# A quarter of the tokens goes densely through all experts, the rest stays routed

## The chip, the cores and the metric

One core of a Trainium2 chip runs the kernel. The metric is the device time of the whole program in microseconds; the median of 3 runs of the kernel before is 869.85 us (869.74 to 871.62). The core has five engines with a queue each, all in order: TensorE (matmuls), VectorE, ScalarE, GpSimd (called POOL in the rows) and SyncE (SP, which here only starts transfers). They wait for each other through semaphores. Matmul results land in PSUM; GpSimd cannot read it in this kernel and gets its data from SBUF.

## What is computed

Self-attention, cross-attention and a mixture of eight experts over 128 x 64 = 8192 tokens of 128 numbers, all in float32, each with a residual:

```python
x = x + attention(layernorm(x))
x = x + cross_attention(ctx, layernorm(x))
x = x + ffn(layernorm(x))

def ffn(x):                              # T = 8192 tokens, E = 8 experts, cap = 1024
    probs = softmax(xt @ Wg)             # [T, 8]
    top_idx = top_k(probs.T, cap)        # each expert takes its 1024 best tokens
    sel[e, top_idx[e]] = True
    tok2exp = where(assigned, argmax(where(sel, pT, -inf)), argmax(pT))
    for e in range(8):                   # each token is served by one expert
        gate = where(tok2exp == e, probs[t, tok2exp], 0)
        out += gate * (gelu(xt @ W1[e]) @ W2[e])     # W1: 128 x 256, W2: 256 x 128
```

Each token ends up with exactly one expert, and an expert may own any number of tokens.

## The kernel before

The tokens lie as 64 tiles of 128 in `x_all`, 16 blocks of 4 tiles. Three functions run one after another, each with a program for every engine.

`attention` does both attentions, paced by a schedule written out by hand. Near its start SyncE also fills the DRAM tensor `slots` with zero rows (L349): 72 x 128 records of 258 numbers (`REC`: the token's x, its normed x, its number, its gate). It also loads all expert weights into `w1` and `w2`, which stay in SBUF.

`router` has these steps:
- For each block VectorE normalises (L1250) into `xn_now` and keeps a copy in `xn` (L1254); TensorE transposes, ScalarE evacuates to `xT`, TensorE multiplies with the gate weights and turns the result back, and ScalarE keeps `logits`.
- VectorE makes the softmax `prob`; TensorE turns it into `lane` form (L1207).
- The search finds each expert's threshold (the 1024th largest probability) digit by digit: `DIGITS` = 15 rounds. In a round VectorE counts against three candidates (L1301), TensorE sums the counts (L1214), and VectorE picks the next candidates (L1311 to L1319).
- VectorE settles ties and makes `onehot`, the one expert of each token (L1325 to L1356); TensorE forms ranks and totals (L1228, L1229).
- VectorE works out `place`, the row in `slots` of each token (L1361 to L1377). Tokens of one expert lie together and each expert begins a new tile. That is why 64 tiles of tokens need up to 71, so `ROUTED` = 72.
- For each of 64 tiles ScalarE copies x and xn into one of 8 `record` buffers (`move`, L1150), VectorE adds place, number and gate (`name`, L1385 to L1387), and GpSimd scatters the 128 records to `slots` with an indirect DMA (`store`, L1101). Buffer u is free once its store has landed (`s_stored`).

`experts` takes the 72 slot tiles in order, with 8 record buffers. SyncE loads a tile (L1468), TensorE transposes (L1497), multiplies with W1 (L1504) and W2 (L1513) of the tile's expert, ScalarE does the Gelu (L1543) and copies the expert's W1 to a fixed place (L1553), VectorE copies W2 (L1595), evacuates the transpose (L1577) and adds gate x result to x (L1584), and GpSimd scatters the 128 rows to `out` (L1481). Rows of empty slots carry a token number out of bounds and are dropped.

GpSimd has one queue for all stores and scatters. The loops over tiles are hardware loops (`Fori`) with 8 tiles a turn.

Of the kernel before, what the change touches and what calls it, by code (L numbers as in the profile page):

```python
# [6 lines left out]
ACT = mybir.ActivationFunctionType  # L7
# [8 lines left out]
P = 128  # L16
# [18 lines left out]
ROUTED = -(-(TILES + EXPERTS - 1) // 8) * 8  # L35
# [14 lines left out]
C_TOKEN = C_RUN + EXPERTS * TILES  # L50
# [6 lines left out]
def constants():  # L57
# [18 lines left out]
    c[:, C_RUN:C_TOKEN] = np.tile(np.arange(TILES) > 0, EXPERTS)[None, :]  # L76
# [859 lines left out]
def router(nc, a, x_all, cst, sh):  # L936
# [3 lines left out]
    with ctx:  # L940
# [10 lines left out]
        LO = TILES // HI  # L951
        w_g = sb("w_g", [P, E])
# [7 lines left out]
        xn = sb("r_xn", [P, TILES, D])  # L960
# [35 lines left out]
        total = sb("total", [P, E, TILES])  # L996
        runs = sb("runs", [P, E, TILES])
        excl = sb("excl", [P, E, TILES])
# [6 lines left out]
        place3 = sb("place3", [P, E, TILES])  # L1005
        place2 = sb("place2", [P, TILES, E])
        place1 = sb("place1", [P, TILES, E])
        place = sb("place", [P, TILES])
        place_i = sb("place_i", [P, TILES], I32)
# [7 lines left out]
        slot_of = [sb(f"slot_of{i}", [P, 1], I32) for i in range(ROUND)]  # L1017

        xT_ps = [pb(f"xT_ps{i}", [P, BLOCK, P]) for i in range(2)]
        logit_ps = [pb(f"logit_ps{i}", [P, BLOCK, E]) for i in range(2)]  # L1020
# [5 lines left out]

        ident = cst[:, C_IDENT:C_IDENT + P]
        same = cst[:, C_SAME:C_SAME + P]

        s_w = sem("r_w")  # L1030
# [43 lines left out]
        def stored(n, u):  # L1074

            return (n - u) * (16 // ROUND) + 16
# [3 lines left out]
        @block.sync  # L1080
        def _(sp):
            sp.dma_start(w_g[:, :], a["L0_ffn_Wg"]).then_inc(s_w, 16)


        @block.gpsimd
        def _(pool):
# [8 lines left out]

            def store(n, u):
# [4 lines left out]
                pool.indirect_dma_start(a["slots"], bass.IndirectOffsetOnAxis(ap=slot_of[u][:, :].bitcast(U32), axis=0),  # L1101
                                        record[u][:, :], None).then_inc(s_stored[u], 16)

            for u in range(ROUND):
                store(u, u)
            with pool.Fori(1, TILES // ROUND) as i:
                for u in range(ROUND):
                    store(i * ROUND + u, u)
            for u in range(ROUND):
                pool.wait_ge(s_stored[u], 16 * (TILES // ROUND))  # L1110

        @block.scalar
        def _(act):
            def evacuate(b, par):
                act.wait_ge(s_xT, b + 1)
                after(act, s_row, b - 1)
                act.activation(xT[par][:, :, :], xT_ps[par][:, :, :], ACT.Copy).then_inc(s_xTe, 1)
# [27 lines left out]
            def move(n, u, again):  # L1145

                if again:
                    act.wait_ge(s_stored[u], stored(n, u) - 16)
# [510 lines left out]
```

## Time and profile before

| | |
|---|---|
| median of 3 runs | 869.85 us (869.74 to 871.62) |
| profiled execution | 868.04 us |
| its span, first to last instruction | 866.2 us |
| PE / PEld busy | 71% / 53% |
| DVE busy | 75% |
| ACT busy | 58% |
| POOL busy | 65% |
| mean granted TensorE clock | 0.876 |

The span is what the rows count in; 1.84 us lie around it. The shares are averages over stages with different owners: until 556 us nearly all engines work, and behind that they take turns. In the rows PE is TensorE's matmuls, PEld its weight loads, PEclk the granted clock (1.00 is 2.4 GHz, 0.50 is 1.2 GHz), and x8 counts the instructions of a merged piece; a float32 matmul is two such instructions. A wait is given as idle time before an instruction with what released it; "issue" means that nothing that the profile shows was waited for.

### The profile page before, as it was taken

The page shows a single profiled execution, that of the slowest core. Times are in us where ns is not written, and L with a number is a line of the kernel's source. Part 1 is how long each engine was busy: PE and PEld are TensorE (multiplying, and loading weights), DVE is VectorE, ACT ScalarE, POOL GpSimd, SP SyncE. Part 2 cuts the span into 40 slices and gives each one's busy share as a digit, 9 for nine tenths or more (in the row PEclk, how much of TensorE's full clock was granted, in tenths as well). Part 3 has the DMA queues.
Part 4 walks back from the last instruction along what each step waited for, and adds up shares of the span by engine and source line. Part 5 has one row for each costly group of instructions (what it writes and reads, how often), then busy time and mean ns, then how long its engine had stood idle before and what let it go on. Part 6 is the DMA issues. An engine that isn't in the chain of part 4 may idle for free. (4 is left out here: it accounts for less than half of the span.)

```text
span 866.2 us, 34355 instructions
## 1 busy us (share of the span) xinstructions
PE 616.4 (71%) x13101; PEld 462.5 (53%) x13101; DVE 648.0 (75%) x1776; ACT 506.1 (58%) x1049; POOL 562.5 (65%) x548
## 2 busy tenths in 40 slices
PE   7778999999988889889989988693011000099991
PEld 3556767767666666666766766441010000088980
DVE  6668888899988889899999988786986222167761
ACT  4546777778777777787877877363000344166550
POOL 5827888888888778878878876200001777447774
PEclk9879999999999999999999999797555555589996
DMA  8961000000000100010000300000000222255550
GB/s 232 319 174 31 2 0 0 0 0 0 0 2 17 28 19 17 14 26 15 14 26 15 93 18 3 2 1 0 0 0 6 104 104 105 72 152 162 161 142 21
DMA packets 50487, 45.41 MB, mean 52 GB/s; under 512 B 13209, under 2 KB 45411, under 8 KB 50428
## 3 DMA queue, kind: packets, MB, share of 16 engines
q1 hardware_dynamic: 45052, 31.94, 13.7%
q0 software_dynamic: 5376, 12.66, 4.2%
q8 instruction: 39, 0.64, 0.3%
q14 instruction: 20, 0.16, 0.1%
HBM read 22.41 MB, written 22.68 MB: 52 GB/s over the span
## 5 line engine op out<-in xcount | busy, mean ns | idle before, releaser
L899 POOL TENSOR_TENSOR logit<-logit,top 128x1024 f32<-128x1024 f32 x128 | 243.7, 1904 | 35.2 <-DVE top L743 35.1
L622 ACT ACTIVATE probT<-probT_ps 128x512 f32<-128x512 f32 x256 | 139.3, 595 | 94.7 <-PE probT_ps L464 93.8
L743 DVE TENSOR_REDUCE top<-logit 128x16 f32<-128x1024 f32 x128 | 156.0, 1219 | 3.3
L464 PE MATMUL probT_ps<-cst,logit 128*128 128x128 f32 x1024 | 141.3, 282 | 9.4 <-ACT logit L617 8.4
L1101 POOL DMA_INDIRECT slots<-record,slot_of x64 | 61.7, 964 | 129.1 <-DVE record L1387 109.9
L617 ACT ACTIVATE logit<-logit 128x1024 f32<-128x1024 f32 x128 | 135.8, 1061 | 1.2 <-POOL logit L899 1.2
L464 PEld LDWEIGHTS probT_ps<-cst,logit 128*128 128x128 f32 x1024 | 112.7, 143 | 42.8 <-issue 34.9
L477 PEld LDWEIGHTS out_ps<-v_bd,probT 128*32 128x32 f32 x8192 | 83.4, 110 | 63.3 <-issue 44.5
L477 PE MATMUL out_ps<-v_bd,probT 128*32 128x18 f32 x8192 | 96.8, 187 | 21.0 <-issue 10.0
L1481 POOL DMA_INDIRECT out<-res,token x72 | 71.0, 986 | 38.0 <-DVE res L1584 19.4
L1497 PE MATMUL f_xT_ps<-cst,f_record 128*128 128x128 f32 x72 | 22.1, 306 | 102.3 <-DMA f_record<-slots 101.6
L869 POOL TENSOR_SCALAR k_bd<-k_sb,cst 128x512 f32<-128x512 f32 x128 | 86.5, 695 | 2.3 <-issue 0.9
L1150 ACT ACTIVATE record<-x_all 128x128 f32 (+1 forms) x64 | 19.7, 307 | 116.1 <-DMA slots<-record,slot_of 116.1
L451 PE MATMUL score_ps<-k_bd,q_sb 32*64 32x256 f32 x2048 | 77.4, 394 | 13.0 <-issue 9.1
L738 DVE TENSOR_TENSOR logit<-score_ps,cst 128x1024 f32<-128x1024 f32 x64 | 77.8, 1215 | 10.9 <-PE score_ps L451 10.8
L888 POOL TENSOR_TENSOR x_all<-x_all,b_out 128x512 f32 (+1 forms) x32 | 40.9, 1278 | 64.7 <-DVE xn L697 64.7
L738 DVE TENSOR_TENSOR logit<-score_ps,mbias 128x1024 f32<-128x1024 f32 x64 | 77.6, 1212 | 3.1 <-PE score_ps L451 2.2
L1497 PEld LDWEIGHTS f_xT_ps<-cst,f_record 128*128 128x128 f32 x72 | 10.5, 145 | 107.8 <-DMA f_record<-slots 106.9
L411 PE MATMUL front_ps<-xT,w_in 128*128 128x512 f32 x94 | 51.7, 632 | 16.3 <-ACT cT L575 13.0
L451 PEld LDWEIGHTS score_ps<-k_bd,q_sb 32*64 32x64 f32 x2048 | 45.2, 133 | 22.1 <-issue 16.1
L612 ACT ACTIVATE v_bd<-front_ps 64x256 f32<-64x256 f32 x124 | 49.5, 399 | 1.6 <-PE front_ps L435 0.5
L747 DVE RECIPROCAL rden<-out_ps 128x32 f32<-128x32 f32 x64 | 22.9, 358 | 34.9 <-PE out_ps L477 34.8
(206 smaller groups left out, 1171.8 us busy)
## 6 DMA issues: line engine op xcount, KB each, us to landing
slots<-empty SPq DMA_DIRECT2D x1, 9288.0 KB, 38.4
f_record<-slots SPq DMA_DIRECT2D x72, 129.0 KB
ctx_in<-in_ctx SPq DMA_DIRECT2D x16, 256.0 KB, 2.6
w<-in_L_ffn_W SPq DMA_DIRECT2D x16, 128.0 KB, 2.5
out<-res,token POOLq DMA_INDIRECT x72, 2.3
slots<-record,slot_of POOLq DMA_INDIRECT x64, 2.5
cst<-in_cst SPq DMA_DIRECT2D x1, 924.0 KB, 7.8
x_all<-in_x SPq DMA_DIRECT2D x2, 256.0 KB, 3.5
```

What stands on the lines that cost most here:

```text
L411: pe.matmul(out, w_in[:, att, i, :], src[:, :, :].rearrange("d t c -> d (t c)"), start=True, stop=True).then_inc(signal, 1)
L451: mm = pe.matmul(score_ps[64 * s:64 * s + 64, g, t, :, :], q_sb[par][CG * g:CG * g + CG, 2 * h + t, 64 * s:64 * s + 64], k_bd[par][CG * g: ...
L464: mm = pe.transpose(probT_ps[:, m, :], logit[2 * w + t][:, 2 * m:2 * m + 2, :], ident)
L477: mm = pe.matmul(o_ps[CG * g:CG * g + CG, t, m, :], probT[t][:, m, CG * g:CG * g + CG], v_bd[par][:, 2 * (2 * h + t) + g // 2, m], start=T ...
L617: act.activation(logit[2 * w + t][:, :, :], logit[2 * w + t][:, :, :], ACT.Exp).then_inc(s_prob, 1)
L622: act.activation(probT[t][:, 4 * half:4 * half + 4, :], probT_ps[:, 4 * half:4 * half + 4, :], ACT.Copy).then_inc(s_pTe, 1)
L738: dve.tensor_tensor(logit[2 * w + t][:, :, :].rearrange("p (g h) k -> p g h k", g=4), score_ps[:, :, t, :, :], bias.unsqueeze(1).unsqueeze ...
L743: dve.tensor_reduce(top[2 * w + t][:, :], logit[2 * w + t][:, :, :], AX.X, ALU.max).then_inc(s_top, 1)
L869: ins = pool.tensor_scalar(k_bd[par][:, :, h, :], k_sb[:, :].rearrange("p (t k) -> p t k", k=SEQ), cst[:, C_HEAD + h:C_HEAD + h + 1], 1.0, ...
L899: pool.tensor_tensor(logit[2 * w + t][:, :, :], logit[2 * w + t][:, :, :], top[2 * w + t][:, :].unsqueeze(2).to_broadcast([P, HEADS, SEQ]) ...
L1101: pool.indirect_dma_start(a["slots"], bass.IndirectOffsetOnAxis(ap=slot_of[u][:, :].bitcast(U32), axis=0), record[u][:, :], None).then_inc ...
L1481: pool.indirect_dma_start(a["out"], bass.IndirectOffsetOnAxis(ap=token[u][:, :].bitcast(U32), axis=0), res[u][:, :], None, bounds_check=TO ...
```

## The change

Tile 0 of each block, 16 tiles in all (`DENSE`), is no longer routed. It still takes part in the selection, since the thresholds depend on all tokens, but its tokens go through all eight experts, and the eight results are added with gate x onehot as weight, so seven of the eight count zero. The other 48 tiles (`PLACED`) are stored, sorted and served as before; `ROUTED` is 56.

- The dense work is cut into 32 groups of 4 tiles x 1 expert. `up(g)` is two matmuls of 512 columns, ScalarE does two Gelus, and `down(g)` is eight matmuls of 128. TensorE issues an `up` or a `down` behind each count matmul of the search (`up(1)` to `up(8)`, `down(0)` to `down(6)`), some more before the rank matmul, and groups 9 to 31 behind it. ScalarE keeps the results of the first 16 groups (`keep_y`), since VectorE is still busy with the search; VectorE adds the groups after it has named the first 8 records.
- ScalarE's moves stand between the Gelus, three behind each from group 13 on. VectorE's names stand between its adds.
- GpSimd copies the transposed tile 0 of each block to `dense_xT` during the projection.
- SyncE writes the dense rows to `out`, four tiles in each of four DMAs.
- `slot_of` is gone: a store takes its places straight from `place_i`.
- In `experts` all 56 record tiles and all results have room of their own: the first 8 tiles are loaded one by one, the rest in six DMAs of 8 tiles, with no wait between. Scatters don't free anything. All loops over tiles are unrolled, in the router's stores too.

```diff
-ROUTED = -(-(TILES + EXPERTS - 1) // 8) * 8
+DENSE = BLOCKS
+PLACED = TILES - DENSE
+ROUTED = -(-(PLACED + EXPERTS - 1) // 8) * 8
...
+        GROUPS = DENSE // BLOCK * E
+        KEPT = GROUPS // 2
+        FIRST_MOVE = 13
...
+        def quarter(g):
+            return g // E, g % E
...
         def _(sp):
             sp.dma_start(w_g[:, :], a["L0_ffn_Wg"]).then_inc(s_w, 16)
+            for q in range(DENSE // BLOCK):
+                sp.wait_ge(s_added, E * (q + 1))
+                sp.dma_start(rows[:, q * BLOCK:q * BLOCK + BLOCK, 0, :],
+                             x_rows[:, q * BLOCK:q * BLOCK + BLOCK, 0, :]).then_inc(s_dense_out, 16)
+            sp.wait_ge(s_dense_out, 16 * (DENSE // BLOCK))
...
+            for b in range(BLOCKS):
+                pool.wait_ge(s_xTe, b + 1)
+                pool.tensor_copy(dense_xT[:, b, :], xT[b % 2][:, 0, :]).then_inc(s_dense_x, 1)
...
+            for n in range(PLACED):
+                store(n, n % ROUND)
...
+            def move(n, u):
+
+                after(act, s_stored[u], stored(n, u))
+                h, l = n // LO + 1, n % LO
+                act.activation(record[u][:, 0:D], x_all[:, l * HI + h, :], ACT.Copy)
+                act.activation(record[u][:, R_NORM:R_NORM + D], xn[:, l, h - 1, :], ACT.Copy).then_inc(s_moved, 1)
+
+            def gelu(g):
+
+                after(act, s_down, g - 1)
+                for c in range(FF // P):
+                    act.wait_ge(s_up, g * (FF // P) + c + 1)
+                    act.activation(dense_hT[g % 2][:, c, :], xT_ps[c][:, :, :].rearrange("p t c -> p (t c)"),
+                                   ACT.Gelu).then_inc(s_gelu, 1)
+
+            def keep_y(g):
+
+                q, e = quarter(g)
+                act.wait_ge(s_down, g + 1)
+                act.activation(dense_y[:, q * BLOCK:q * BLOCK + BLOCK, e, :], logit_ps[g % 2][:, :, :],
+                               ACT.Copy).then_inc(s_y_kept, 1)
+
+            for n in range(ROUND):
+                move(n, n)
+            moved = ROUND
+            for g in range(GROUPS):
+                gelu(g)
+                if 1 <= g <= KEPT:
+                    keep_y(g - 1)
+                if g >= FIRST_MOVE:
+                    for n in range(moved, min(moved + 3, PLACED)):
+                        move(n, n % ROUND)
+                    moved = min(moved + 3, PLACED)
+            for n in range(moved, PLACED):
+                move(n, n % ROUND)
...
+            def up(g):
+
+                q, e = quarter(g)
+                for c in range(FF // P):
+                    after(pe, s_gelu, (g - 1) * (FF // P) + c + 1)
+                    pe.matmul(xT_ps[c][:, :, :].rearrange("p t c -> p (t c)"), w1[:, e * (FF // P) + c, :],
+                              dense_xT[:, q * BLOCK:q * BLOCK + BLOCK, :].rearrange("d t c -> d (t c)"),
+                              start=True, stop=True).then_inc(s_up, 1)
+
+            def down(g):
+
+                q, e = quarter(g)
+                pe.wait_ge(s_gelu, (g + 1) * (FF // P))
+                if g - 2 < KEPT:
+                    after(pe, s_y_kept, g - 1)
+                else:
+                    pe.wait_ge(s_added, g - 1)
+                for t in range(BLOCK):
+                    for c in range(FF // P):
+                        mm = pe.matmul(logit_ps[g % 2][:, t, :], dense_hT[g % 2][:, c, t * P:t * P + P],
+                                       w2[:, e * (FF // P) + c, :], start=(c == 0), stop=(c == FF // P - 1))
+                mm.then_inc(s_down, 1)
+
+            pe.wait_ge(s_dense_x, BLOCKS)
+            pe.wait_ge(s_xTe, BLOCKS)
+            up(0)
             pe.wait_ge(s_prob, 1)
...
             for n in range(DIGITS):
                 pe.wait_ge(s_cnt, n + 1)
                 pe.matmul(count_ps[:, 0:3], same_half[:, :], count[:, :], start=True, stop=True).then_inc(s_tot, 1)
+                if n % 2 == 0:
+                    up(n // 2 + 1)
+                else:
+                    down(n // 2)
...
+            down(7)
             pe.wait_ge(s_chosen, 1)
...
+            up(9)
+            down(8)
+            up(10)
 
             pe.wait_ge(s_onehot, 1)
...
+            for g in range(9, GROUPS - 2):
+                down(g)
+                up(g + 2)
+            down(GROUPS - 2)
+            down(GROUPS - 1)
...
+            def add(g):
+
+                q, e = quarter(g)
+                if g < KEPT:
+                    dve.wait_ge(s_y_kept, g + 1)
+                else:
+                    dve.wait_ge(s_down, g + 1)
+                if e:
+                    dve.wait_ge(s_added, g)
+                for t in range(BLOCK):
+                    x = x_all[:, (q * BLOCK + t) * HI, :]
+                    y = dense_y[:, q * BLOCK + t, e, :] if g < KEPT else logit_ps[g % 2][:, t, :]
+                    ins = dve.scalar_tensor_tensor(out=x, in0=y, scalar=dense_gate[:, q * BLOCK + t, e:e + 1], in1=x,
+                                                   op0=ALU.mult, op1=ALU.add)
+                ins.then_inc(s_added, 1)
+
+            for n in range(ROUND):
+                name(n, n)
...
+            named = ROUND
+            for g in range(GROUPS):
+                until = min(PLACED, max(ROUND + g + 1, 3 * (g - FIRST_MOVE) + ROUND + 2))
+                for n in range(named, until):
+                    name(n, n % ROUND)
+                named = max(named, until)
+                add(g)
...
-            for u in range(ROUND):
-                load(u, u)
-            with sp.Fori(1, ROUNDS) as i:
-                for u in range(ROUND):
-                    load(i * ROUND + u, u)
+            for n in range(ROUND):
+                sp.dma_start(record[:, n, :], a["slots"][n * P:(n + 1) * P, :]).then_inc(s_one[n], 16)
+            for i in range(1, ROUNDS):
+                sp.dma_start(record[:, i * ROUND:(i + 1) * ROUND, :],
+                             a["slots"][i * ROUND * P:(i + 1) * ROUND * P, :].rearrange("(t p) r -> p t r", p=P)
+                             ).then_inc(s_eight[i], 16)
...
-                dve.tensor_copy(token[u][:, :], record[u][:, R_TOKEN:R_TOKEN + 1].bitcast(I32))
```

## Rows read from the trace of the kernel before

**Rows 1.** Timeline of TensorE in the router: start us, us, engine line op
```profile
596.04 1.12 PE L1207 MATMUL lane_ps<-cst,prob 128*128 128x128 f32 x4 [4.43 <-DVE prob L1283]
...
600.15 0.16 PE L1214 MATMUL count_ps<-count,same_half 128*128 128x3 f16 x1 [3.00 <-DVE flags L1301]
...
641.50 0.18 PE L1214 MATMUL count_ps<-count,same_half 128*128 128x3 f16 x1 [2.77 <-DVE flags L1301]
...
656.15 2.08 PE L1228 MATMUL rank_ps<-onehot,cst 128*128 128x512 f32 x2 [6.81 <-DVE onehot L1356]
658.02 1.92 PE L1229 MATMUL total_ps<-onehot,cst 128*128 128x512 f32 x2
```

**Rows 2.** Timeline of VectorE behind the search
```profile
655.40 0.69 DVE L1356 TENSOR_TENSOR onehot<-hit,first 128x512 f32<-128x512 f32 x1
...
660.70 1.22 DVE L1362 TENSOR_TENSOR_SCAN runs<-cst,total 128x512 f32<-128x512 f32 x1
...
667.25 0.19 DVE L1377 CAST place_i<-place 128x64 int32<-128x64 f32 x1
```

**Rows 3.** Timeline of GpSimd: first and last of 64 stores and 72 scatters
```profile
668.72 1.24 POOL L1101 DMA_INDIRECT slots<-record,slot_of  x1 [109.89 <-DVE record L1387]
...
748.67 0.96 POOL L1101 DMA_INDIRECT slots<-record,slot_of  x1 [0.30 <-DMA slots<-record,slot_of]
766.01 0.99 POOL L1481 DMA_INDIRECT out<-res,token  x1 [16.38 <-DVE res L1584]
...
857.70 0.98 POOL L1481 DMA_INDIRECT out<-res,token  x1 [0.30 <-issue]
```

**Rows 4.** Timeline of SyncE where the experts' stage begins
```profile
757.07 27.62 SPq L1468 DMA_DIRECT2D f_record<-slots  x25
```

**Rows 5.** Page: span, and TensorE's granted clock in 40 equal slices
```profile
span 866.2 us, 34355 instructions
...
PEclk9879999999999999999999999797555555589996
```

**Rows 6.** Waits from 690 us on: engine line waited for: total, times, longest
```profile
POOL out L1481 <- DVE res L1584: 19.4, 11, 16.4
```

**Rows 7.** Timeline of TensorE near the start, at full clock
```profile
10.78 1.02 PE L411 MATMUL probT_ps<-xT,w_in 128*128 128x512 f32 x2
11.64 1.05 PE L507 MATMUL probT_ps<-w_in,xT 128*128 128x128 f32 x8
```

**Rows 8.** Groups by line: xcount | busy us, mean ns | idle before, releaser
```profile
L622 ACT ACTIVATE probT<-probT_ps 128x512 f32<-128x512 f32 x256 | 139.3, 595 | 94.7 <-PE probT_ps L464 93.8
...
L1543 ACT ACTIVATE hT<-h_ps 128x256 f32<-128x256 f32 x72 | 27.6, 384 | 31.9 <-PE h_ps L1504 30.0 <-issue 1.6
```

**Rows 9.** Timelines of VectorE (62 us) and ScalarE (671 us)
```profile
62.11 1.13 DVE L697 SCALAR_TENSOR_TENSOR xn<-x_all,mv,rstd 128x128 f32<-128x128 f32 x4
...
671.70 0.31 ACT L1150 ACTIVATE record<-x_all 128x128 f32 x1 [74.56 <-DMA slots<-record,slot_of]
```

**Rows 10.** Stretches: from:to us, engines' busy us (x instructions), PEclk, DMA share, GB/s
```profile
64.00:66.00 2.00, 1.15 (x65) 0.96 (x66) 1.97 (x4) 0.12 (x1) 2.00 (x2) 1.00 0.40 117
551.00:553.00 2.00, 0.88 (x39) 0.54 (x28) 0.78 (x2) 0.00 (x0) 0.00 (x0) 0.97 0.00 0
553.00:555.00 2.00, 1.39 (x5) 0.93 (x4) 0.00 (x0) 0.38 (x1) 0.00 (x0) 0.50 0.00 0
```

**Rows 11.** DMA issues: out<-in engine op xcount, KB each, us to landing
```profile
slots<-empty SPq DMA_DIRECT2D x1, 9288.0 KB, 38.4
...
ctx_in<-in_ctx SPq DMA_DIRECT2D x16, 256.0 KB, 2.6
```

**Rows 12.** Stretch in which TensorE stands still, at the end of the fill
```profile
50.96:55.59 4.63, 0.01 (x1) 0.01 (x1) 0.21 (x1) 1.06 (x2) 1.90 (x1) 0.89 0.98 279
```

**Rows 13.** Timeline of TensorE in the fill: the two stops
```profile
43.35 0.69 PE L451 MATMUL score_ps<-k_bd,q_sb 32*64 32x256 f32 x14 [3.70 <-issue]
...
55.59 0.93 PE L477 MATMUL out_ps<-v_bd,probT 128*32 128x18 f32 x50 [4.63 <-issue]
```

More of the change, by code:

```diff
@@ L1143, in _ @@
             act.wait_ge(s_kept, BLOCKS)
-            def move(n, u, again):
-                if again:
-                    act.wait_ge(s_stored[u], stored(n, u) - 16)
-                for at, rows in ((0, x_all), (R_NORM, xn)):
-                    ins = act.activation(record[u][:, at:at + D], rows[:, bass.ds(n, 1), :].rearrange("p o d -> p (o d)"),
-                                         ACT.Copy)
-                ins.then_inc(s_moved, 1)
-            for u in range(ROUND):
-                move(u, u, False)
-            with act.Fori(1, TILES // ROUND) as i:
-                for u in range(ROUND):
-                    move(i * ROUND + u, u, True)
+            def move(n, u):
[27 more added lines that the diff above has]
+                move(n, n % ROUND)
         @block.tensor
@@ L1378, in _ @@
             dve.wait_ge(s_place, 2)
-            def name(i, n, u, again):
-                if again:
-                    dve.wait_ge(s_stored[u], stored(n, u) - 16)
-                at = bass.ds(i * (ROUND // HI) + (u % HI) * LO + u // HI, 1)
-                dve.tensor_copy(slot_of[u][:, :], place_i[:, at])
-                dve.tensor_copy(record[u][:, R_TOKEN:R_TOKEN + 1].bitcast(I32), token_i[:, at])
-                dve.tensor_copy(record[u][:, R_GATE:R_GATE + 1], gate[:, at]).then_inc(s_places, 1)
@@ L1389, in _, with name @@
-            for u in range(ROUND):
-                name(0, u, u, False)
-            with dve.Fori(1, TILES // ROUND) as i:
-                for u in range(ROUND):
-                    name(i, i * ROUND + u, u, True)
+            def name(n, u):
+                after(dve, s_stored[u], stored(n, u))
+                at = DENSE + n
+                dve.tensor_copy(record[u][:, R_TOKEN:R_TOKEN + 1].bitcast(I32), token_i[:, at:at + 1])
+                dve.tensor_copy(record[u][:, R_GATE:R_GATE + 1], gate[:, at:at + 1]).then_inc(s_places, 1)
@@ L1396, in _ @@
+            for n in range(named, PLACED):
+                name(n, n % ROUND)
             link(dve.tensor_tensor(owner[:, :, :], last_tile[:, :].unsqueeze(1).to_broadcast([P, ROUTED, E]),
@@ L1458, in expert, with arrived @@
             return (packed >> (BITS * u)) & (EXPERTS - 1)
[L1460 to L1462 removed]
+        def arrived(n):
+            return s_one[n] if n < ROUND else s_eight[n // ROUND]
         @block.sync
         def _(sp):
[L1466 to L1474 removed]
+            for n in range(ROUND):
[4 more added lines that the diff above has]
+                             ).then_inc(s_eight[i], 16)
         @block.gpsimd
@@ L1527, in _ @@
             turn(1, 1)
[L1528 to L1534 removed]
+            for n in range(ROUTED):
+                tile(n, n % ROUND, n < 2, n >= ROUTED - 2)
             down(ROUTED - 2, ROUND - 2)
```

154 lines of the change are left out of this document (68 added, 86 removed).

## The prediction

> **What bounds the kernel now.** I read the page first (slices, clock), then the timeline of each engine from 556 us on, then the waits, and last the first 60 us. Attention fills the first 556 us, and the diff touches nothing in it except the size of one background transfer. The rest is a chain of stages, and each has one owner. After the router's projection TensorE idles 4.43 us before it turns the probabilities at 596.04. The search is VectorE's: 15 rounds, the count matmuls start at 600.15 and 641.50, so 2.954 us a round, in which TensorE works 0.18 us and then idles 2.77 [rows 1]. The placing arithmetic ends at 667.4 [rows 2]. Then GpSimd stores 64 tiles, first issue 668.72, last 748.67: 79.95/63 = 1.27 us each [rows 3]. Its tail (end of issuing, landing, closing the queue) lasts until SyncE loads the first record at 757.07, 8.4 us after the last issue [rows 3, 4]. Then GpSimd scatters 72 tiles, 766.01 to 857.70: 91.69/71 = 1.291 us each, and the span ends 8.5 us after the last issue [rows 3, 5]. GpSimd waited for results 19.4 us in all, of which 16.4 was the one wait for the first tile, so the experts' stage goes at the pace of the scatters and not of the matmuls [rows 6]. From the first load on that is 8.94 + 71 x 1.291 + 8.5 = 109.1 us, and 757.07 + 109.1 = 866.2, the span.
>
> **The change, part by part.**
>
> **Experts' stage, 16 tiles fewer.** 16 x 1.291 = 20.7 us less. First-tile latency (8.94) and tail (8.5) stay; the loads are issued in the same order for the first eight tiles. Scatters no longer need a free result buffer, but they hardly waited for one. The stage becomes 8.94 + 55 x 1.291 + 8.5 = 88.4 us. The removed token copy (0.15 us on VectorE) and the removed loops lie under the scatters: nothing. TensorE, ScalarE and VectorE each take less than 1.29 us a tile already, since GpSimd rarely waited [rows 6].
>
> **Dense work: its price.** A 512-column f32 matmul at full clock is two instructions, and starts 10.78 and 11.64 are one matmul apart: 0.86 us. Eight instructions of 128 columns last 1.05, so 0.11 us each once the last one's latency of about 0.15 is off [rows 7]. So `up` (2 matmuls of 512) costs 1.72, `down` (8 matmuls of 128, 16 instructions) 1.78, and 32 groups 112 us. At the lower level (1.2 GHz) one 512-column matmul is 658.02 - 656.15 = 1.87 us [rows 1], so about double. ScalarE pays 2 Gelu of 512 columns (a 256-column one is 0.384, a 512-column copy 0.595: I take 0.6 each) and for 16 groups a 0.6 copy [rows 8]. VectorE pays 4 multiply-adds a group: 4 of that size and from SBUF cost 1.13 [rows 9]; I take 1.25 with the wait.
>
> **What the search hides.** One `up` or `down` (1.75) stands behind each count matmul, against 2.95 us a round: hidden at full clock, with 1 us idle left. `up(0)` runs before the probabilities are ready. Round one is the exception: after `up(0)` TensorE idles until 596.04 and again until 600.15, so `up(1)` runs at the lower level and lasts 3.4 instead of 1.7; count 1 waits behind it: +0.7. Does the clock stay up with a gap of 1 us in every round? TensorE was granted 1.00 through 64 to 66 us with 1.15 of 2 us busy; at 553 to 555 it was granted 0.50, behind 551 to 553 with 0.88 busy [rows 10]. The rounds (1.9 of 2.95 busy) look more like the first; I take full clock. The other bound is every round at 3.6 us, +10; a few fallen rounds give +1 to +3. Against it the four transposes (1.12) and small count matmuls get shorter: -0.7. Groups 7 to 10's blocks (`down(7)` 1.8; `up(9)`, `down(8)`, `up(10)` 5.2 us) fit in VectorE's stretches before `onehot` at 655.40 + 0.69. So `onehot` is ready at 656.2, no change. The rank and total matmuls (3.8 us at the lower level) take 1.8: -2.0. The placing arithmetic shrinks by a quarter in width: seven operations of 0.69 to 1.22 on 512 columns [rows 2] lose 0.13 to 0.27 each, -1.2. The first store moves from 668.7 to 665.7.
>
> **Stores.** 48 instead of 64: the last issue at 665.7 + 47 x 1.27 = 725.4, with the tail 733.8. That would be 23.3 us sooner than before, if stores set the end. They don't.
>
> **The dense tail sets the end of the router.** From 658.1 TensorE still has 23 `down` and 21 `up`: 23 x 1.78 + 21 x 1.72 = 77.1 us, to 735.2. Three in-order queues can hold it up. ScalarE: from group 13 on each Gelu is followed by three `move`s that wait for stores eight tiles back; a stored tile is seen 671.70 - 668.72 = 2.98 us after its issue [rows 3, 9]. The three advance at 3.81 us against 3.50 for a group on TensorE: 14 groups could cost 4.3 us. GpSimd's store is in turn behind these moves, but has eight buffers (10 us) of slack. VectorE: `name(8)` waits for the first store, seen at 668.7, and stands ahead of `add(0)`. An add with its name costs 1.5 us, so `add(16)`, which `down(18)` waits for, ends at 668.7 + 17 x 1.5 = 694.2. TensorE would be there at 658.1 + 9 x 3.50 = 689.6: +4.6. The two delays overlap, since both come before group 27: I take 4.6 and not their sum. TensorE ends at 739.8, the last add 1.4 later, and the last dense output DMA (256 KB, issue 0.4, landing 2.6 like `ctx_in` [rows 11]) at 744.2; GpSimd's tail is over by then. First record load at 744.5: 12.6 us earlier than 757.07. The 16 GpSimd copies of a transposed tile during the projection gate ScalarE two blocks later, and GpSimd has nothing else there: nothing.
>
> **Slot fill.** The fill of `slots` drops from 9288 to 7224 KB. It lands 38.4 us after its issue [rows 11], and near its end, with the DMA share at 0.98 and 279 GB/s, TensorE stands still for 4.63 us, put down to issue and to no semaphore: I read it as instructions that came late. The clock falls behind that [rows 12, 13]. 2064 KB less at 279 GB/s end the fill 7.6 us sooner, before that stall. Gain 4.63 plus a little for the clock: 4.9. Ends: 0 (the stall moves and stays as long) and 8 (stall and all of the slow stretch).
> The Trainium skill speaks against this gain: "Runtime: NRT & Kernel Launch", section Instruction fetch mechanics, calls the crossing of an instruction block mostly hidden, and "DMA: Bandwidth & Descriptors", section Queues, rings and completion order, lets each DMA engine take turns between queues. By these the fill couldn't starve the fetch and the gain would be 0; the trace's idle 4.63 us disagrees, as far as "issue" can be read as a fetch.
>
> **Sum.** Span 866.2 - 12.6 (router ends sooner) - 20.7 (fewer scatters) - 4.9 (fill) = 828.0. The profiled run took 868.04, 1.84 over its span, and the median of the runs is 1.8 over the profiled run: 828.0 + 1.84 + 1.8 = 831.6.
>
> **The rivals.**
> (a) The fill's stall stays. For it: an earlier stop of 3.70 us in the same fill survives anyway [rows 13], and what is late may depend on where code blocks fall. Against it: the stall lies at the fill's end. All else as above: 836.5. It is the result that the two pages named above would give.
> (b) The record burst starves the experts' stage. 7.2 MB of records are now asked for at once, some 27 us at the fill's 279 GB/s, and the code is unrolled, so TensorE must fetch more of it just then. Two or three stops of 4.6 us, of which GpSimd's slower pace (TensorE needs about 1.0 us a tile) swallows a part: +4 to +9, taken as 7: 838.6. Against it: in the profile the same traffic, spread over the stage, hardly made a scatter wait [rows 6].
> (c) Slower: TensorE's clock stays at the lower level through the dense work. The search's rounds become 3.6 us (+10), `up` and `down` behind it overrun by 3, and the 77.1 us become 154 (+77): 831.6 + 10 + 3 + 2 + 77 = 924. It decides from the point where the router's end passes 757.07 + 20.7 + 4.9 = 782.7, 38 us later than forecast, that is when half of the dense tail runs at 1.2 GHz. Against it: in the projection and in the experts' stage TensorE is as busy as it would be here and was granted 0.9 or more [rows 5].
> (d) The dense tail is hidden better: no wait at `down(18)` and none for moves, 827; or worse, both delays in full, 836. These belong to the forecast's width.
>
> **How the numbers follow.** Forecast with (d): 0.66; (a) 0.14; (b) 0.12; (c) 0.04; a further 0.04 for something that none of these names, with either sign. The range goes from 821 (fill 8 us, tail hidden, short first tile) to 844 ((b) with both delays); a and b lie in it, c outside. A difference of 0.2% (1.7 us) is about what can be told from none. Faster 0.95, same 0.01, slower 0.04.
>
> **What would show it.** Rounds stay at 2.95 us but for the first; first store near 661 (665.7 less the fill's 4.9), stores 1.27 us apart without gaps; `down(18)` waits for VectorE; TensorE ends about 10 us after the last store's issue; the first record load follows the last dense output and not GpSimd's tail, near 739.6; 56 scatters at 1.29. TensorE idle for "issue" at 50 us should be gone. Wrong would be: gaps between stores that wait for ScalarE, a granted clock of 0.5 after 605, or scatters waiting for results.

## The result and the profile after

The changed kernel takes 828.06 us (median of 4 runs, 825.72 to 828.70) against 869.80 (869.34 to 871.62): ratio 0.9515, 95% interval 0.9493 to 0.9538. The profiled execution took 828.70, its span 826.9. The forecast was 831.6, from 821 to 844.

The page after: the span, the engines, TensorE's granted clock in 40 slices, and two of the DMA issues (KB each, us to landing).

```profile
span 826.9 us, 33966 instructions
...
PE 703.6 (85%) x13597; PEld 522.2 (63%) x13597; DVE 649.9 (79%) x1688; ACT 529.0 (64%) x1064; POOL 537.7 (65%) x532
...
PEclk9889999999999999999999999988989999999995
...
slots<-empty SPq DMA_DIRECT2D x1, 7224.0 KB, 30.5
...
out<-x_all SPq DMA_DIRECT2D x4, 256.0 KB, 2.3
```

The seven slices at 0.5 in [rows 5] are gone; the one slice at 0.5 that is left is the last, in which TensorE has nothing to do. Now TensorE's timeline through the search, against [rows 1].

```profile
595.11 0.66 PE L1283 MATMUL lane_ps<-cst,prob 128*128 128x128 f32 x4 [2.52 <-DVE prob L1374]
599.02 0.16 PE L1291 MATMUL count_ps<-count,same_half 128*128 128x3 f16 x1 [3.26 <-DVE flags L1392]
599.05 3.76 PE L1260 MATMUL xT_ps<-dense_xT,w 128*128 128x512 f32 x4
602.61 0.21 PE L1291 MATMUL count_ps<-count,same_half 128*128 128x3 f16 x1
...
640.96 0.18 PE L1291 MATMUL count_ps<-count,same_half 128*128 128x3 f16 x1 [0.82 <-DVE flags L1392]
...
654.59 0.91 PE L1313 MATMUL rank_ps<-onehot,cst 128*128 128x384 f32 x2 [1.59 <-DVE onehot L1447]
655.34 0.81 PE L1314 MATMUL total_ps<-onehot,cst 128*128 128x384 f32 x2
```

`up(1)` (L1260) runs at the lower level (granted clock 0.50 from 599 to 603 us): 3.76 us for what takes 1.88 later. It holds the second count 3.59 us behind the first; the other 13 rounds are (640.96 - 602.61)/13 = 2.95 us with a block of dense work in each. The rank matmul takes 0.91 us, for 384 columns at full clock, where [rows 1] have 2.08 for 512.

GpSimd's timeline: the first and the last store, the first and the last scatter, against [rows 3].

```profile
663.69 1.24 POOL L1132 DMA_INDIRECT slots<-record,place_i  x1 [75.42 <-DVE record L1476]
...
723.65 0.96 POOL L1132 DMA_INDIRECT slots<-record,place_i  x1 [0.31 <-DMA slots<-record,place_i]
748.20 0.99 POOL L1589 DMA_INDIRECT out<-res,f_record  x1 [23.59 <-DVE res L1674]
...
819.39 0.98 POOL L1589 DMA_INDIRECT out<-res,f_record  x1 [0.30 <-issue]
```

48 stores at 59.96/47 = 1.28 us, 56 scatters at 71.19/55 = 1.29. SyncE's timeline shows who ends the router: the record loads (L1579) follow the dense outputs (L1107; the last is issued at 677.78 + 59.11 - 0.37 = 736.52), 15.9 us behind the last store, where [rows 3, 4] have 8.4.

```profile
677.78 59.11 SPq L1107 DMA_DIRECT2D out<-x_all  x4
739.53 3.67 SPq L1579 DMA_DIRECT2D f_record<-slots  x8
743.23 13.02 SPq L1581 DMA_DIRECT2D f_record<-slots  x6
```

VectorE's `name(8)`, `add(0)` behind it, `add(15)`, `add(16)` and `add(31)`, and TensorE's `down(18)` and last two blocks:

```profile
667.70 0.15 DVE L1475 COPY record<-token_i 128x1 int32<-128x1 int32 x1 [3.88 <-DMA slots<-record,place_i]
667.77 0.14 DVE L1476 COPY record<-gate 128x1 f32<-128x1 f32 x1
667.83 1.13 DVE L1490 SCALAR_TENSOR_TENSOR x_all<-dense_y,dense_gate,x_all 128x128 f32<-128x128 f32 x4
...
686.58 1.16 DVE L1490 SCALAR_TENSOR_TENSOR x_all<-dense_y,dense_gate,x_all 128x128 f32<-128x128 f32 x4
...
687.78 1.11 DVE L1490 SCALAR_TENSOR_TENSOR x_all<-logit_ps,dense_gate,x_all 128x128 f32<-128x128 f32 x4
...
735.37 1.13 DVE L1490 SCALAR_TENSOR_TENSOR x_all<-logit_ps,dense_gate,x_all 128x128 f32<-128x128 f32 x4 [0.66 <-PE logit_ps L1274]
```

```profile
689.04 2.02 PE L1274 MATMUL logit_ps<-w,dense_hT 128*128 128x128 f32 x16 [1.36 <-DVE x_all L1490]
...
731.60 3.73 PE L1274 MATMUL logit_ps<-w,dense_hT 128*128 128x128 f32 x32
```

And the two stops of [rows 13] while the slots are filled:

```profile
43.15 0.68 PE L453 MATMUL score_ps<-k_bd,q_sb 32*64 32x256 f32 x14 [3.15 <-issue]
52.10 0.62 PE L479 MATMUL out_ps<-v_bd,probT 128*32 128x18 f32 x50 [1.34 <-issue]
```

### The profile page after: what moved, and what is told of

It reads as the page before. It is cut to its first block and busy times, and to the rows that moved or that the text cites. A ratio compares the mean times of both kernels' runs of the same rounds, so it can differ in the third digit from the quotient of the medians.

```text
span 826.9 us, 33966 instructions
## 1 busy us (share of the span) xinstructions
PE 703.6 (85%) x13597; PEld 522.2 (63%) x13597; DVE 649.9 (79%) x1688; ACT 529.0 (64%) x1064; POOL 537.7 (65%) x532
## 5 line engine op out<-in xcount | busy, mean ns | idle before, releaser
L745 DVE TENSOR_REDUCE top<-logit 128x16 f32<-128x1024 f32 x128 | 156.0, 1218 | 3.3
L479 PEld LDWEIGHTS out_ps<-v_bd,probT 128*32 128x32 f32 x8192 | 83.5, 110 | 64.5 <-issue 47.3
L479 PE MATMUL out_ps<-v_bd,probT 128*32 128x18 f32 x8192 | 96.9, 187 | 21.6 <-issue 8.9
L1132 POOL DMA_INDIRECT slots<-record,place_i x48 | 46.6, 970 | 89.8 <-DVE record L1476 78.8
L453 PE MATMUL score_ps<-k_bd,q_sb 32*64 32x256 f32 x2048 | 76.0, 390 | 12.4 <-issue 8.5
L1589 POOL DMA_INDIRECT out<-res,f_record x56 | 55.4, 990 | 40.4 <-DVE res L1674 27.6
L1274 PEld LDWEIGHTS logit_ps<-w,dense_hT 128*128 128x128 f32 x512 | 61.9, 193 | 13.0 <-issue 12.8
L1274 PE MATMUL logit_ps<-w,dense_hT 128*128 128x128 f32 x512 | 63.4, 278 | 1.4 <-DVE x_all L1490 1.4
L1260 PE MATMUL xT_ps<-dense_xT,w 128*128 128x512 f32 x128 | 63.0, 615 | 0.0
L1186 ACT ACTIVATE dense_hT<-xT_ps 128x512 f32<-128x512 f32 x64 | 36.3, 591 | 27.4 <-PE xT_ps L1260 27.4
## 6 DMA issues: line engine op xcount, KB each, us to landing
slots<-empty SPq DMA_DIRECT2D x1, 7224.0 KB, 30.5
```

The lines of the kernel that those rows point to most:

```text
L453: mm = pe.matmul(score_ps[64 * s:64 * s + 64, g, t, :, :], q_sb[par][CG * g:CG * g + CG, 2 * h + t, 64 * s:64 * s + 64], k_bd[par][CG * g: ...
L479: mm = pe.matmul(o_ps[CG * g:CG * g + CG, t, m, :], probT[t][:, m, CG * g:CG * g + CG], v_bd[par][:, 2 * (2 * h + t) + g // 2, m], start=T ...
L745: dve.tensor_reduce(top[2 * w + t][:, :], logit[2 * w + t][:, :, :], AX.X, ALU.max).then_inc(s_top, 1)
L1260: pe.matmul(xT_ps[c][:, :, :].rearrange("p t c -> p (t c)"), w1[:, e * (FF // P) + c, :], dense_xT[:, q * BLOCK:q * BLOCK + BLOCK, :].rear ...
L1274: mm = pe.matmul(logit_ps[g % 2][:, t, :], dense_hT[g % 2][:, c, t * P:t * P + P], w2[:, e * (FF // P) + c, :], start=(c == 0), stop=(c == ...
L1589: pool.indirect_dma_start(a["out"], bass.IndirectOffsetOnAxis(ap=record[:, n, R_TOKEN:R_TOKEN + 1].bitcast(U32), axis=0), res[:, n, :], No ...
```

## Experiments

In what follows a block is one `up` or one `down` (1.75 us at full clock) and a half block is half of its matmuls. The lead of a kernel is how much earlier than the kernel before it reaches a point; its tail is the work that is left behind a given point.

Two readings of the traces had to be tested. The lead at the first count is only 600.15 - 599.02 = 1.1 us, not 4.9: is the fill worth 1 or 5 us? And the router's end stands 15.9 us behind the last store: is it the dense tail alone that is paid there, and what was the search's cover worth?

### The fill: its size, its place, and the yardstick

`after_again` is the changed kernel. The other two:

```diff
 fill_9288
-  empty[:, :].unsqueeze(1).to_broadcast([P, ROUTED, REC])
+  empty[:, :].unsqueeze(1).to_broadcast([P, ROUTED + 16, REC])
 fill_late: no fill ahead of the loops; in load(c), c >= 2, behind the mask's load
+  sp.dma_start(a["slots"][bass.ds((c - 2) * 4 * P, 4 * P), :]...,
+               empty[:, :].unsqueeze(1).to_broadcast([P, 4, REC])).then_inc(s_slots, 16)
```

> The changed kernel once more, as the yardstick for its three neighbours on the same chip: 828 us, 826 to 829 as in its first four times. Nothing hangs on it but the differences.

> The changed kernel, but its slots and the fill of them keep the old size, 9288 KB instead of 7224 KB. The prediction took the whole shorter stop at 52 us to reach the end (4.9 us), so by it this kernel takes 833 us. The rival reads the two traces: the lead of 3.8 us at 250 us has shrunk to 1.1 us when the search begins, since the cross-attention stage waits on transfers and on code and gives it back; then this kernel takes 829 us (+1.1), and its second stop at about 52 us is 4.6 us long again, as before.

> The changed kernel, but the fill of 7224 KB isn't issued in one piece ahead of the self-attention loop; it goes out in 14 pieces of 516 KB, one behind each mask load of the cross-attention loop. If a stop at the start were lost time to the end, both stops (3.15 and 1.34 us) go and the kernel takes 824 us (-4). If what is won there is given back in the cross-attention stage, the two stops go and the router starts at most 1 us earlier: 827 us. If the pieces collide with the loads of context and mask that they stand beside, it is slower than 828 us, at most by 14 x 2 us. In each case TensorE has no wait of over 1 us at issue between 40 and 56 us.

Measured: `after_again` 827.57 us (ratio to before 0.9523, 0.951 to 0.9536), `fill_9288` 830.43 (0.9554, 0.9536 to 0.9572), `fill_late` 822.07 (0.9453, 0.9434 to 0.9472). So the size is worth 2.9 us and the place another 5.5. By the intervals each of these differences is good to about 2 us: the size lies between the two theories (833 and 829 us) and decides against neither with certainty, and the place may be worth just the 4.5 us of the two stops. TensorE's timeline of `fill_9288` has the second stop back, 5.20 us long; the one of `fill_late` has none over 1 us:

```profile
41.96 1.15 PE L453 MATMUL score_ps<-k_bd,q_sb 32*64 32x256 f32 x14 [3.15 <-issue]
...
55.60 0.93 PE L479 MATMUL out_ps<-v_bd,probT 128*32 128x18 f32 x50 [5.20 <-issue]
```

```profile
46.13 0.62 PE L479 MATMUL out_ps<-v_bd,probT 128*32 128x18 f32 x50 [0.86 <-issue]
```

How much of that reaches the router was read from the starts of VectorE's 128 maximum reductions (L743 before, L745 after), as differences to the kernel before at five of its times:

```
us (before)           45     81    243    345    540
after               -0.2   -3.5   -3.6   -2.4   -1.3
after_again         -0.1   -3.3   -4.0   -3.7   -2.7
fill_9288           -0.9    0.0   -0.5   -0.2   +0.4
fill_late           -4.5   -8.4   -8.3   -8.2   -7.1
8 runs, one fill of 7224 KB, mean   -4.1 at 81, -2.8 at 540 (from +0.1 to -6.3)
4 runs, fill in pieces, mean        -9.2 at 81, -7.3 at 540 (from -6.9 to -8.0)
```

The mean lead at 81 us is near the forecast (4.1 for 4.9), against one profile of the kernel before. Behind 243 us executions of the same code lose between 0 and 4 us of it; the first profile lost 2.3, which made me take the gain for 1.1. At 540 us `fill_9288` stands 3.2 us behind the mean of the eight (+0.4 against -2.8), which agrees with the 2.9. The eight are executions of seven programs with the same attention code on at least three chips; what part of the scatter is the chip's or the program's isn't separated. The waits for issue in the cross-attention loop are a part of the loss: at L479 near 268, 286 and 304 us they were 1.17, 1.46 and 1.49 us in the first profile of the changed kernel and 0.90, 0.91 and 0.94 in `after_again`. What decides their length wasn't tried. The pieces (3.4 us to landing each) did no harm that the kernel's time shows; no kernel without a fill was run, so their own price isn't known.

The Trainium skill ("Runtime: NRT & Kernel Launch", Instruction fetch mechanics) calls the crossing of an instruction block mostly hidden. Here the stop near 50 us lasts 0.86 us in `fill_late`, 0.86 to 1.94 in the eight executions with 7224 KB, and 4.63 (before) and 5.20 (`fill_9288`) with 9288. The stop near 43 us is 3.15 us in all nine executions of the changed code with the fill in one piece, and gone in `fill_late`. So the long stops go with the fill; a wait of under 1 us is there with the fill elsewhere too.

That "issue" is a wait for code was a reading in the prediction; the DMA packets in the traces bear it out. These are the DMA queues (packets, MB, share of 16 engines) while TensorE stands still in [rows 12]:

```profile
q1 hardware_dynamic: 1246, 1.28, 96.6%
q8 instruction: 1, 0.02, 1.6%
```

The one packet of the queue `instruction` is 16 KB; it starts at 53.16 us, lands at 54.32, and TensorE goes on at 55.59. In the profile after it lands at 50.80 and TensorE goes on at 52.10, in `fill_9288` at 54.19 and 55.60, in `fill_late` at 44.71 and 46.13. Of 24 waits for issue of 0.8 us or more in `before`, `after` and `fill_late`, 21 end 1.2 to 1.6 us behind such a landing. The packet itself takes 1.0 to 1.2 us at each of these four stops, with the fill beside it or not; what differs is when it starts (9.0 us behind the one before it in the profile after, 12.4 in the kernel before, 7.4 in `fill_late`). Why it starts later beside a large fill isn't shown.

### The experts' stage of the kernel before

```diff
-  record = sb("f_record", [P, ROUTED, REC]); res = sb("res", [P, ROUTED, D]); 56 tiles written out
+  record, token, res: 8 buffers each; loads as buffers come free; Fori over rounds of 8
```

> The changed kernel with the experts' stage of the kernel before: eight record buffers and eight result buffers, loads one by one as buffers come free, loops of eight tiles instead of 56 written out, for the same 56 tiles. The prediction put residence and the written-out loop at nothing: 828 us, within 1 us. A rival: the shorter tail behind the last scatter (7.5 against 8.5 us) and the shorter start (8.67 against 8.94) come from them, then 829.3 us. The other rival, that the burst of record loads and the long code starve the stage: then this kernel is faster than the changed one by over 1 us.

Measured 826.78 us (0.951, 0.9493 to 0.9526), 0.8 below its yardstick and within the intervals: residence and written-out loops in the experts' stage are worth less than the 2 us that these runs can tell apart. Its GpSimd timeline:

```profile
749.61 0.99 POOL L1594 DMA_INDIRECT out<-res,token  x1 [24.23 <-DVE res L1697]
...
820.67 0.98 POOL L1594 DMA_INDIRECT out<-res,token  x1 [0.30 <-issue]
```

With its first load at 740.41 the first scatter comes 9.2 us later (after: 748.20 - 739.53 = 8.7), the 56 take 71.06 (71.19), and the span of 827.9 ends 7.2 later (826.9 - 819.39 = 7.5). So the shorter tail (8.5 before) doesn't come from the new form of the stage, and the burst of record loads holds up no scatter.

### Dense work left out, and moved behind the rank

```diff
 dense24
-  GROUPS = DENSE // BLOCK * E; KEPT = GROUPS // 2
+  GROUPS = 24; KEPT = 16            (and SyncE writes 3 of 4 dense outputs)
 dense_behind
-  up(0) ahead of the lanes; up or down in each round; down(7); up(9), down(8), up(10)
-  for g in range(9, GROUPS - 2):
+  up(0); up(1)
+  for g in range(GROUPS - 2):       (all behind rank and total)
-  FIRST_MOVE = 13
+  FIRST_MOVE = 0                    (dense_behind2: 3)
```

> The changed kernel without the last 8 of the 32 dense groups: the last four dense tiles are left out of the output. Theory: TensorE ends 28 us earlier, but GpSimd's stores and the wait for them end the router at 731.8 instead of 739.5: 820.5 us (-7), a quarter of what the work left out takes. Rival: the dense work alone sets the end, 800 us (-28). Rival: the dense work stands hidden behind the stores altogether, 828 us.

> The changed kernel with all 64 blocks of the dense work behind the rank and total; nothing of it between the search rounds or between the choice and the one-hot, ScalarE's moves from group 0 on. Theory: the 20 blocks that were hidden come out in full: 20 x 1.75 = 35 us, less the 0.65 us of the first round and 1.4 + 1.7 us of waits: 859 us (+31). The time between counts without them is 2.94 us and the clock of TensorE in the search is low again. Rival: VectorE's adds or the stores set the pace of the tail, not TensorE; then +20 or less.

> The changed kernel with all dense work behind the rank, as in the run before it of that name, but ScalarE's moves start with group 3, so that its queue doesn't stand before the first store has landed (8.08 us of TensorE's wait there). Theory: 20 hidden blocks at 1.75 us, and two to three blocks at the low clock, since TensorE comes out of the search at it: 864 us (+36), 10 less than its predecessor. Without anything hidden in the search the change would thus give back all but some 5 us of its gain. Rival: the wait was not ScalarE's order; then 874 again.

`dense24`: 818.12 us (0.94, 0.9376 to 0.9425), 2.4 under the theory; both rivals (800 and 828) are out. TensorE's dense work ends 27 us sooner, the kernel only 9.5. The last store is at 724.84 and SyncE's first load follows 7.33 us later:

```profile
709.59 0.37 SPq L1107 DMA_DIRECT2D out<-x_all  x1
732.17 3.80 SPq L1579 DMA_DIRECT2D f_record<-slots  x8
```

In the changed kernel that would be 723.65 + 7.3 = 731.0, and the load is at 739.53. So by the two profiles 8.5 us of the dense tail are paid (9.5 by the times, with the same scatter as above); whatever lies under that is covered by the stores.

`dense_behind`: 874.59 us (1.0054, 1.0035 to 1.0074), 15.6 over the theory: a miss, and by my own edit. TensorE's timeline points at most of it: ScalarE's `move(8)` stood ahead of the second group's Gelu and waited for the first store. TensorE waited 8.08 us and fell to the lower level again.

```profile
655.98 4.28 PE L1260 MATMUL xT_ps<-dense_xT,w 128*128 128x512 f32 x8
660.10 1.95 PE L1274 MATMUL logit_ps<-w,dense_hT 128*128 128x128 f32 x16
670.12 3.78 PE L1260 MATMUL xT_ps<-dense_xT,w 128*128 128x512 f32 x4 [8.08 <-ACT dense_hT L1186]
```

`dense_behind2`, with the moves from group 3 on: 864.90 us (0.9933, 0.9908 to 0.9958), 9.7 less than that and 0.9 over the theory. So the wait was ScalarE's order. The cover of the search and of the choice behind it is worth 864.9 - 827.6 = 37 of the change's 42 us, 35 of it for the 20 blocks, and a place in one in-order queue can cost 10. The stretch from 600 to 640 us (busy us of PE, PEld, DVE, ACT, POOL, then PEclk, DMA share, GB/s) of `dense_behind2`, and the one of the changed kernel from 606 to 640:

```profile
600.00:640.00 40.00, 3.01 (x15) 1.85 (x15) 37.44 (x146) 0.00 (x0) 0.00 (x0) 0.50 0.00 0
```

```profile
606.00:640.00 34.00, 24.16 (x131) 15.42 (x129) 32.30 (x126) 10.15 (x17) 0.00 (x0) 1.00 0.00 1
```

The lower level costs the search nothing: rounds are 2.95 us in both, since VectorE sets them. It costs whatever comes behind it: in `dense_behind2` rank and total take 654.83 - 652.11 = 2.72 us up to `up(0)` instead of 655.99 - 654.59 = 1.40, and `up(0)` and `up(1)` together 5.13 instead of 3.4.

### Twice the price of a block, and two blocks in a round

```diff
 dense_double: in up and down
-  each matmul once
+  each matmul twice (down: the whole pair of passes, start=(c == 0) again)
 four_halves: on top of ahead2_fill_late below
-  dense(2 if n in (0, DIGITS - 1) else 3)
+  dense(2 if n in (0, DIGITS - 1) else 4)
```

> The changed kernel with each dense matmul issued twice, so that a block costs 3.5 us, what the prediction's rival of a low clock made of it. Theory: rounds of 3.54 us instead of 2.95 (14 x 0.6 = 8.6), the choice chain 6.6 us longer, 44 blocks behind the rank at 3.5 us (+77): the router ends 90 us later, 918 us, slower than the kernel before by 48 us. Rival: a block's second pass is overlapped with the first and costs less than 1.75 us; then below 900.

> The kernel beside this one, but four half blocks (two blocks, 3.50 us) in each of the 13 full search rounds instead of three (2.63 us). Theory: a round lasts as long as the longer of VectorE's chain (2.95 us) and TensorE's queue (3.50 us and the count), so rounds of 3.54 us: the last count 13 x 0.59 = 7.7 us later, and since the stores set the router's end, nothing of it comes back: 819 us. Rival: the counts pass, rounds stay 2.95 us, and the time stays 811.

`dense_double`: 918.71 us (two runs; 1.0552, 1.0511 to 1.0594), as expected and slower than before by 49. That is 91 us over the changed kernel, where the prediction's rival (c) had added 92 for a clock that stays low (924). It shows what blocks of twice the length cost; the blocks ran at full clock here (0.971 on average), so it says nothing on whether the clock would stay low. `four_halves`: 821.42 us (0.943, 0.9406 to 0.9454), 9.2 over its neighbour of 812.26, 2.4 over the theory. Its TensorE shows no idle time in the full rounds, and such a round is 3.61 us, 3.50 of dense work and 0.11 for the count (0.04 forecast):

```profile
611.02 0.17 PE L1310 MATMUL count_ps<-count,same_half 128*128 128x3 f16 x1
611.05 1.96 PE L1265 MATMUL xT_ps<-dense_xT,w 128*128 128x512 f32 x4
612.85 1.95 PE L1280 MATMUL logit_ps<-w,dense_hT 128*128 128x128 f32 x16
614.63 0.17 PE L1310 MATMUL count_ps<-count,same_half 128*128 128x3 f16 x1
```

### A better order

If 8.5 us of the dense tail are paid and a round has 1 us of TensorE left, more of the work belongs into the rounds.

```diff
+  up(1)                                   behind the lane transposes
-  up(n // 2 + 1) or down(n // 2)          one block in a round
+  dense(3 if n < DIGITS - 1 else 2)       the next three half blocks of the row
+                                          down(0), up(2), down(1), up(3), ...
-  down(7); up(9), down(8), up(10)         between the last count and the rank
+  dense(1), dense(2); dense(7)
-  KEPT = 16; FIRST_MOVE = 13
+  KEPT = 24 (dense_y used as a ring of 16 groups); FIRST_MOVE = 19
+  gelu(0) ahead of the first eight moves; add(0) to add(2) ahead of name(8);
+  moves and names paced anew (11 moves in 4 groups instead of 12)
 ahead2_fill_late, besides
+  dense(2) in the first round; one half moved ahead of the wait for the scan; FIRST_MOVE = 18
```

> The changed kernel with the same work in another order: the second block of the dense work in front of the first search round, three half blocks in each round instead of two, seven instead of six between the choice and the one-hot, GELU of group 0 ahead of the first eight moves, sums of 24 groups instead of 16 carried out of PSUM by ScalarE, three adds in VectorE's wait for the first store. Theory: the dense tail is all that stands behind GpSimd's own tail, so 9 more blocks of 1.75 us ahead of the rank end TensorE's dense work near 717 us, the router then ends with GpSimd (last store 723.7 + 8.1 = 731.8, less 0.6 for a full first round), the first record load starts at 732 instead of 739.5, and the kernel takes 820 us (-7.5). Rounds stay 2.95 us. Rival: the third half block delays each count, rounds of 3.1 us or more put back 2 us and more: 822 us or over. Rival: VectorE or ScalarE can't keep the pace of the stores (gaps over 1.4 us between stores), then 823 to 828.

> The order of the kernel before this one and the fill in 14 pieces in the cross-attention loop. The two savings lie in different stages and should add: 822.1 - 7.5 = 814.5 us. If the record loads or stores meet the late fill, or the lead is given back before the router, 817 or over.

> The kernel with the new order and the late fill, with three places mended that its trace shows: two half blocks in the first round (its four and a half at the low clock held the second count back to 4.72 us after the first), one half block moved to where TensorE waits for the scan (it had delayed the count of ties by 0.9 us), and ScalarE's moves from group 18 instead of 19 (they left gaps of 2.64 and 2.2 us between stores). Theory: 0.9 + 2.2 us and up to 1.1 of the first round: 811.4 us, from 810.5 to 812.5. Rival: the router's end isn't set by the stores any more; then 814.5, no change.

Measured: `dense_ahead` 820.73 us (0.9444, 0.9419 to 0.9468), `ahead_fill_late` 814.49 (0.9364, 0.9345 to 0.9383), `ahead2_fill_late` 812.26 (0.9322, 0.93 to 0.9344). The first two are on the theory; the third is 0.9 above its 811.4 and within its range; which of its three repairs paid isn't separated. The new order is worth 827.6 - 820.7 = 6.8 us. A round of `dense_ahead` holds 1.5 blocks, the profile shows no idle time of TensorE in it, and it still takes 2.95 us:

```profile
602.46 0.18 PE L1310 MATMUL count_ps<-count,same_half 128*128 128x3 f16 x1
602.50 1.96 PE L1265 MATMUL xT_ps<-dense_xT,w 128*128 128x512 f32 x4
604.30 1.05 PE L1280 MATMUL logit_ps<-w,dense_hT 128*128 128x128 f32 x8
605.41 0.18 PE L1310 MATMUL count_ps<-count,same_half 128*128 128x3 f16 x1
```

Two faults of `dense_ahead` were read from its own trace (GpSimd, store 8) and from that of `ahead_fill_late` (TensorE, first round at the lower level):

```profile
673.28 0.95 POOL L1132 DMA_INDIRECT slots<-record,place_i  x1 [1.66 <-ACT record L1179]
```

```profile
592.89 0.16 PE L1310 MATMUL count_ps<-count,same_half 128*128 128x3 f16 x1 [0.53 <-DVE flags L1403]
592.91 3.76 PE L1280 MATMUL logit_ps<-w,dense_hT 128*128 128x128 f32 x16
596.47 1.30 PE L1265 MATMUL xT_ps<-dense_xT,w 128*128 128x512 f32 x2
597.61 0.17 PE L1310 MATMUL count_ps<-count,same_half 128*128 128x3 f16 x1
```

The gaps in the stores are gone in `ahead2_fill_late`, and its first record load waits for GpSimd's stores again: 724.65, 6.92 us behind the last store at 717.73.

```profile
657.48 1.24 POOL L1132 DMA_INDIRECT slots<-record,place_i  x1 [74.81 <-DVE record L1487]
...
717.73 0.96 POOL L1132 DMA_INDIRECT slots<-record,place_i  x1 [0.30 <-DMA slots<-record,place_i]
```

This kernel is 6.8% under the kernel before, and 15.3 us under `after_again`.

## Why the prediction was right

The mechanism was: experts' stage shorter by its scatters, the router ended by the dense tail, the search as cover. All three hold. The time was 3.5 us too high: 1.1 in the span (828.0 for 826.9), and 2.4 since the prediction put the median 1.8 over the profiled run and it came 0.6 under it; which side it falls on is chance. Under the 1.1 lie larger errors of opposite sign (in us, from the two profiles):

| step | forecast | measured |
|---|---|---|
| Slot fill, lead at the first count | 4.9 | 1.1 in this profile; 2.9 by `fill_9288` |
| First count to TensorE's start on the tail | 58.0 | 57.0 |
| TensorE's tail | 77.1 + 4.6 = 81.7 | 79.3 |
| its end to the first record load | 4.7 | 4.2 |
| experts' stage | 88.4 | 87.4 |

So it was luck that the first record load fell on 739.53 us for a forecast of 739.6: the lead was 3.8 us short in this profile, and the terms between were 3.9 us too long.

**Experts' stage, 16 tiles fewer.** Right: 55 x 1.294 between the scatters; only the tail was 7.5 instead of 8.5, which `experts_before` (7.2) shows to be no effect of the new form.

**Dense price.** Right: a group takes 3.50 us on the trace.

**What the search hides.** Right: rounds of 2.95, the first +0.64 for +0.7, the clock at 1.00 behind it. The cover was worth 37 us (`dense_behind2`). The prediction saw the 1 us left in each round and made nothing of it; `dense_ahead` put half a block there.

**Onehot, rank and total, placing.** The first store follows the first count by 64.7 us instead of 68.6: -3.9 for -3.0 in all. The chain from the last count to `onehot` took 13.6 instead of 14.6; the prediction had only 0.7 for all shorter transposes and small matmuls, and set it against the first round. The step to the scan is 2.4 shorter, not 2.0. (The recorded terms, -2.0 and -1.2, move the first store to 665.5 and not to the 665.7 that is written; the sum would shift by 0.2 us.)

**The dense tail sets the end.** Right in kind: 8.5 us behind GpSimd's own tail (`dense24`). The wait at `down(18)` was there and was mis-sized: 1.36 us, not 4.6. A name and an add take 1.20 us (687.78 - 686.58) to 1.27 together and not 1.5: VectorE's two narrow copies start 0.07 us apart although each is shown as 0.14, and the next copy starts 1.05 us after an add of four operations that is shown as 1.13 and was taken as 1.25. The first store was seen later than forecast, 667.70 - 663.69 = 4.0 us behind its issue and not 2.98, which took a part of this back. ScalarE's moves cost TensorE 0.2 us twice instead of up to 4.3.

**Slot fill.** The step that failed in size: taken as 4.9, it is 2.9 by `fill_9288`, give or take 2. The fill did land 7.9 us sooner (38.4 and 30.5 us). The stop shrank (4.63 to 1.34, up to 1.94 in other executions), but it didn't vanish, and up to 4 us of a lead are lost again before the router. Rival (a), the stall stays as long, is wrong: the stop did shorten, and the size is worth something.

**Rival (b)** is wrong: behind the first, no scatter starts more than 0.3 us after the end of the one before it, and the looped stage with eight buffers is neither slower nor faster. **Rival (c)** didn't happen: the granted clock is 1.00 from 606 us to the end of the dense work. **Rival (d)**, the tail hidden better, is what happened in part.

**The signs.** The rounds, the stores 1.27 us apart without gaps, `down(18)` waiting for VectorE, the record load behind the dense output and the scatters at 1.29 came as said. The first store came at 663.69 and not near 661, since the lead was short. TensorE was still idle for issue at 50 us. Its end was put "about 10 us" behind the last store, but the prediction's own numbers give 739.8 - 725.4 = 14.4 us: the 10 leaves out the wait of 4.6. Measured are 735.3 - 723.65 = 11.7.

## What to carry to other kernels

Where one engine runs a chain of small steps, another engine's queue can be filled to the length of the chain's period and not further: up to 2.63 of 2.95 us was free, and 3.50 made every round 3.61. Behind such cover ask which tail is the longer and how far it sticks out (here 8.5 us of the 28 that were left out), since only that is left to win. A large background write isn't free because nobody waits for it: move it out of the stretch in which the engines stop for issue, and time that change by itself over several runs, as the lead in one profile says little after 400 us of other work.

## What was unexpected of the hardware

- A write of 7224 KB in the background cost 5.5 us (give or take 2) more of the kernel's time in one piece at the start than in 14 pieces of 516 KB beside later loads (`after_again` against `fill_late`).
- TensorE's stops for issue end 1.2 to 1.6 us behind a 16 KB packet of the DMA queue `instruction` (21 of 24 of 0.8 us or more in three traces); beside 9288 KB of fill that packet started late, and TensorE stood still for 4.63 and 5.20 us.
- The same attention code differs by up to 6 us between eight executions at 540 us with one fill (from +0.1 to -6.3 against before), and by 1.1 between four with the fill in pieces.
- TensorE at 0.50 of its clock did the search in the same time as at 1.00; the price comes in the block behind the idle stretch, 3.76 us instead of 1.88, and in whatever waits for it.
- The wait from GpSimd's last store to the next stage is 6.9 to 7.3 us in the five profiles where nothing else is late, against 8.4 before; why it is shorter isn't known.
